# Reordering the mixer's unit on TensorE, ScalarE and VectorE in a one-core decoder layer

## What was changed

Only the order of calls changes; no instruction is added or removed.

- TensorE: the sum of the squares of projections 0 and 1 goes ahead of projection 2, projection 3 follows projection 2 at once, and the sum of projections 2 and 3 goes ahead of `next_states`.
- ScalarE: the coefficients of the next unit are scaled in quarter 1, behind the state copies, where it was quarter 0, behind the norms.
- VectorE: `residual` goes ahead of `read_out(u, 1)`, `mask(u, 0)` ahead of `inputs(u, 2)`, and inside `read_out` the `factors` step comes one pair of multiplications earlier.

```diff
@@ TensorE
                     causal_products(u, gp)
                     if more:
+                        summed(un, gn, 0)
                         projected(un, gn, 2)
-                        summed(un, gn, 0)
+                        projected(un, gn, 3)
                     mixed_states(u, gp)
                     if more:
-                        projected(un, gn, 3)
+                        summed(un, gn, 1)
                     next_states(u, gp)
-                    if more:
-                        summed(un, gn, 1)
                     mixed_values(u, gp)
@@ ScalarE
                     states(u, gp)
                     if u + 1 < NU:
+                        if gp == 1:
+                            coefs(u + 1)
                         if gp == 2:
                             decays(u + 1)
...
                         norms(un, gn)
-                    if gp == 0 and u + 1 < NU:
-                        coefs(u + 1)
@@ VectorE, read_out
+                if between is not None:
+                    factors(between)
                 for i in range(2):
                     need(scaled[i])
                     V.tensor_tensor(split(fc[:, :, i]), rows(0, 1, 2 * gp + i), twice(bc[:, gp, 2, i, :]), ALU.mult)
-                if between is not None:
-                    factors(between)
@@ VectorE, the loop over units
                 inputs(u, 1)
-                read_out(u, 1)
                 if u > 0:
                     residual(u - 1)
+                read_out(u, 1)
+                mask(u, 0)
                 inputs(u, 2)
-                mask(u, 0)
                 read_out(u, 2, n0 + 3)
```

## The computation

```python
value = silu(conv); dt = ...; kd = ...; A = exp(A_log)
bc = einsum('bti,oi->bto', value, W_bc).reshape(Bsz, Tlen, H, 4, N)
bc = bc / (sqrt(sum(bc * bc, axis=-1, keepdims=True)) + EPS)
Bz, Bx, Cz, Cx = (bc[..., 0, :], bc[..., 1, :], bc[..., 2, :], bc[..., 3, :])
def step(carry, inp):
    z, s = carry
    S = 1.0 / (1.0 + dt * k + dt * dt * A)
    z = S * (z - dt * A * s + dt * (Bz * u))
    s = s + dt * z + dt * (Bx * u)
    y = einsum('bhn,bhnd->bhd', Cz, z) + einsum('bhn,bhnd->bhd', Cx, s)
    return (z, s), y
y = (y + skip * value) * silu(gate)
return einsum('bti,oi->bto', y, W_out)
```

## Baseline

| What | Value |
|---|---|
| median of three runs | 2938.17 us |
| profiled execution, its own time and its span | 2935.39 us, 2933.6 us |
| TensorE busy, whole span | 2668.6 us (91%) |
| VectorE busy, whole span | 2012.2 us (69%) |
| ScalarE busy, whole span | 998.0 us (34%) |
| 500 to 1500 us (all mixer): mean TensorE, VectorE, ScalarE busy | 94.50%, 95.08%, 35.81% |
| output product (L773) of one unit, start of its first matmul, and of the next unit | 1009.22 us, 1111.80 us |
| two projections in a row (L680, 32 matmuls) in that unit | 7.07 us |
| one time of `factors` (L1062) to SyncE's issue of its store, in that unit | 1033.85 us to 1034.10 us |

### One profiled run, no edit

How to read it: one execution, slowest core, us unless ns; L and a number is a source line. 1 busy time by engine, 2 the same in 40 slices (tenths; PEclk the granted TensorE clock), 3 DMA queues, 4 the chain that set the end, 5 groups by cost and what they waited for, 6 DMA issues and landing times. The chain is left out here.

```text
span 2933.6 us, 88712 instructions
## 1 busy us (share of the span) xinstructions
PE 2668.6 (91%) x37140; PEld 2054.2 (70%) x37140; DVE 2012.2 (69%) x6608; ACT 998.0 (34%) x2109; POOL 266.0 (9%) x213
## 2 busy tenths in 40 slices
PE   7955999999999999999999999789989999999996
PEld 3434787887887888887788788533335667888885
DVE  8647999999999999999999999655656200111111
ACT  4633333433333343333334333133324212333332
POOL 0000000000000000000000000000000660434342
PEclk9977999999999999999999999879998999999999
DMA  8873444354244425424442542300006322777777
GB/s 283 233 208 101 106 109 106 73 132 112 72 113 109 114 65 134 115 73 106 111 113 63 139 108 69 108 20 1 1 1 235 107 96 89 208 197 208 200 203 215
DMA packets 250899, 356.09 MB, mean 121 GB/s; under 512 B 71195, under 2 KB 173612, under 8 KB 241836
## 3 DMA queue, kind: packets, MB, share of 16 engines
q1 hardware_dynamic: 230092, 325.64, 39.7%
q0 software_dynamic: 20448, 25.29, 4.0%
HBM read 263.04 MB, written 89.60 MB: 120 GB/s over the span
## 5 line engine op out<-in xcount | busy, mean ns | idle before, releaser
L680 PE MATMUL ring<-valt,wbc 128*128 128x256 f32 x4096 | 937.4, 385 | 29.2 <-DMA valt<-valt_scratch 28.3
L680 PEld LDWEIGHTS ring<-valt,wbc 128*128 128x128 f32 x4096 | 771.0, 192 | 138.3 <-issue 30.7
L843 ACT COPY bc<-ring 128x512 f32<-128x512 f32 x256 | 150.0, 586 | 956.9 <-PE ring L680 956.9
L1005 DVE TENSOR_TENSOR uu<-phi,coef 128x64 f32<-128x64 f32 x1748 | 306.0, 214 | 4.9 <-issue 0.2
L2244 DVE TENSOR_SCALAR f_yr<-fp_y,f_meta 128x256 f32<-128x256 f32 x110 | 48.8, 480 | 378.3 <-PE fp_y L2031 378.3
L1011 DVE TENSOR_TENSOR phi<-phi,uu 128x64 f32<-128x64 f32 x1748 | 305.1, 214 | 0.1
L2022 PE MATMUL fp_h<-f_xrt,f_w 128*128 128x256 f32 (+1 forms) x992 | 202.5, 358 | 14.7 <-DMA f_b<-in_b_dram 13.9
L2031 PE MATMUL fp_y<-f_w,f_hT 128*128 128x256 f32 x880 | 207.4, 388 | 9.3 <-ACT f_hT L2105 3.1
L2105 ACT ACTIVATE f_hT<-fp_h,f_b 128x256 f32<-128x256 f32 (+1 forms) x248 | 111.4, 449 | 306.0 <-PE fp_h L2022 302.7
L1901 POOL COPY f_xn<-f_gk 128x32 f32<-128x32 f32 x3 | 0.7, 242 | 2290.0 <-DVE f_rowid L2222 2286.8
L1916 POOL DMA_INDIRECT out_dram<-f_yr,f_meta x110 | 170.8, 1553 | 340.3 <-DVE f_yr L2244 230.1
(11 more groups left out here) (249 smaller groups left out, 3881.0 us busy)
## 6 DMA issues: line engine op xcount, KB each, us to landing
f_w<-in_W_dram SPq DMA_DIRECT2D x128, 512.0 KB, 4.3
coef<-par_scratch SPq DMA_DIRECT2D x128, 256.0 KB, 6.2
fb<-fac_scratch SPq DMA_DIRECT2D x256, 128.0 KB, 3.0
fc<-fac_scratch SPq DMA_DIRECT2D x256, 128.0 KB
vtok_scratch<-p_vtok SPq DMA_DIRECT2D x32, 512.0 KB, 7.9
dub<-vtok_scratch SPq DMA_DIRECT2D x16, 1024.0 KB, 6.1
pinv<-par_scratch SPq DMA_DIRECT2D x64, 256.0 KB, 4.7
xg_scratch<-f_fill SPq DMA_DIRECT2D x16, 903.0 KB, 14.7
```

The costliest lines, as they stand in the source:

```text
L680: mm = pe.matmul(ring[:, p % 2, v * UT:(v + 1) * UT], wbc[:, k, g, first + v, :], valt[:, u % 2, k, :], start=(k == 0), stop=(k == 3))
L843: nc.scalar.copy(bc[:, gp, first:first + 2, i // 2, :], o).then_inc(bc_ready, 1)
L1005: made[k] = mark(V.tensor_tensor(uu[:, :, k].rearrange("p i (g b) -> p i g b", b=B), phi[:, t, ::-1, k, :].rearrange("p i (g b) -> p i g b ...
```

## Measured

The kernel now needs 1.3% more time.

The changed kernel took 2976.69 us (median of four runs, 2966.45 to 2982.19) against 2938.17 us: a ratio of 1.0127, with a 95% interval of 1.0091 to 1.0163. It is slower; 2895 us were forecast, and the range ended at 2918 us. The profiled execution, the shortest of the four, took 2966.45 us, with a span of 2964.6 us. (From L842 on, a line of the changed kernel has a number that is one less than before, but for those that moved.)

What follows compares the result with a forecast made beforehand. The prediction took a loop through TensorE and VectorE (95% busy) as the bound; about 2.9 us saved 15 times, 43 us off 2938.17 us, gave 2895 us, range 2873 to 2918 us, with nothing counted for moving the coefficients.

Steps and rivals of the forecast that it cites:

- VectorE's part: Quarter 0: waits for norms and, ahead of inputs(2) and inputs(3), for factors; about 2.9 of 4.0 us saved, 15 times: 43 us.
- the wait for residual: TensorE's wait for residual to free yp; residual a whole read_out earlier removes it, about 2.6 us a unit.
- the 1.8 us a unit by which the sums stood right behind their squares: TensorE's sums no longer stand right behind the squares they need; 1.8 us a unit goes.
- VectorE then sets the period: After about 2.9 us a unit saved, TensorE's further savings become waiting for inputs of quarter 0.
- The norms come 4 to 6 us earlier within the unit: ScalarE's norms some 4 to 6 us earlier, so VectorE reaches the factors, moved up by 1.2 us, without a wait.
- The half-clock stretch behind the wait for residual: TensorE's stretch at 0.50 granted clock after its wait for residual; should go with that wait, no separate size.
- The way to the other side: TensorE's new wait heading quarter 0 halves both projections' rate (7.07 us), norms later, about 2950 us; no separate chance given.

## Looking back

### Why the prediction was wrong

The main cause of the loss: in its new order TensorE runs out of instructions. The outputs from the state, a sum, the next states, the outputs from the values and the turned inputs (128, 32, 64, 32 and 8 recorded matmuls, each with a weight load) now follow one another without a projection between. Of the small ones TensorE uses up 256 instructions in 2.0 us (128 matmuls of the outputs from the state took 1.99 us), while in no trace did two packets of 256 instructions start less than 3.2 us apart. TensorE stood at the edges of such packets for 84.6 us of 1000 (42 stops, each at the same place modulo 256 in its stream), against 9.4 us before, and after the longer stops ran at half clock, 71.7 us of 1000 against 23.9 us. With TensorE's order alone put back the kernel took 2895.43 us; with the changed order kept, but 128 of these matmuls replaced by 8 large ones of nearly the same time (the states are then left out of the outputs), it took 2900.63 us, and the issue rows fell from 85.1 to 15.4 us. Together these show it: the order is the same and TensorE's time for that work nearly so, and the instructions are fewer.

- *VectorE's part: three waits in quarter 0, 4.0 us a unit, of which 2.9 us go, 43 us in all.* Right, on its own. With VectorE's and ScalarE's new orders and TensorE's old one the kernel took 2895.43 us, 42.3 us less than the kernel before in the same comparison (2937.74 us), and a unit fell from 102.55 to 99.94 us; 99.7 us were implied. The waits for norms and factors fell from 39.9 to 14.3 us of 1000, or to 17.9 us with a row of 3.6 us ahead of the same inputs that names VectorE's own `hc`.
- *TensorE saves the wait for residual and the 1.8 us a unit by which the sums stood right behind their squares.* Here the prediction failed. Both waits went (23.3 and 18.3 us of 1000). But the move of projection 3 was judged by semaphores alone, as a move that only takes waits away, and what it costs in instructions was put at nothing; it measured 84.6 us of stops in 1000 us, against 9.4 us before. The projections were also the stretches that use few instructions, so that packets can catch up: one projection is 16 recorded matmuls with their weight loads, 32 instructions in 3.72 us. The old order had projection 3 between the outputs from the state and the next states; the new one has projections 2 and 3 together, 7.17 us, ahead of both. The profile before had a hint: stops put down to issue at the sums and at the outputs from the values (rows of 4.6 and 3.1 us).
- *VectorE then sets the period.* Wrong for the change as a whole; with TensorE's old order VectorE was the busier engine (972.46 us of 1000, TensorE 961.36). After the change TensorE waited for no other engine between 500 and 1500 us, and VectorE was busy for 918.71 us of 1000 where it had been for 950.85. Residual and mask, moved forward, stood and waited for a late TensorE (17.6 and 20.0 us).
- *The norms come 4 to 6 us earlier within the unit.* They did, and it was lost behind them. From the start of a unit's output product to the end of the norms that follow in quarter 0, a unit took 24.0 us on average before and 19.6 us after (units that began between 500 and 1500 us); the two slowest after, 22.5 and 23.0 us, had stops of 3.9 and 2.9 us ahead. By the next quarter's norms only 0.8 of these 4.4 us was left (48.3 us before, 47.5 us after). VectorE, earlier itself, still waited 7.9 us of 1000 for norms, against 8.0 us before.
- *The half-clock stretch behind the wait for residual goes with it.* That one went, but other stops brought half-clock time back threefold (71.7 us of 1000 against 23.9).
- *The way to the other side, 2950 us: a new wait of TensorE for VectorE at the head of quarter 0 lets the clock fall during the projections.* No such wait was there in the changed kernel. It appeared where the kernel became faster: 41.5 us of 1000, with 54.6 us at half clock, in the kernel of 2900.63 us, and did little harm there.

What stays open: the parts don't add up. TensorE's new order alone cost 0.27% (0.10 to 0.43), the other two orders together gained 1.43%, and all three lost 1.27%. With TensorE's order in place, VectorE's adds about 0.8%, and ScalarE's, for which nothing was counted, about 0.2%. Both times the half-clock time is larger, and so is the time in stops of over 2 us: 23.8 us of 1000 with TensorE's order alone, 50.3 us with all three, while the shorter stops fell from 47.0 to 34.3 us. All 15 of these long stops of the changed kernel fell where other transfers filled at least 79% of the DMA engines' time as TensorE began the 256 instructions ahead of the stop. So it may be that the other two orders moved TensorE's dense runs into the busy times of the DMA engines; no run moved the transfers, and that they are the reason isn't shown.

### What to carry to other kernels

Where an engine issues many small instructions, as TensorE does here, its order is also a schedule for its supply of instructions: count them over a run, and keep a few long ones between two dense runs, rather than collecting all dense work in one place. "Issue" idle time in the middle of a group that has no wait, ending behind a packet of the instruction queue, was the sign here. A reordering that gains on one engine should be timed apart from one on another: here 1.43% were gained and hidden by the part that looked like a free extra, which alone cost only 0.27%.

### What the runs showed of the hardware that was not expected

TensorE went on 1.2 to 1.6 us after an instruction packet had ended at each of its stops of over 0.6 us in the changed kernel between 500 and 1500 us, and always at the same place modulo 256 in its stream, give or take one. In every kernel with all its small matmuls, packets started 6.4 to 6.8 us apart on average in that stretch and never less than 3.2 us; dense small matmuls used one up in 2.0 us. Where the DMA engines were less than 60% filled, such a stop of the changed kernel ended 3.0 to 3.8 us after TensorE had begun the 256 instructions ahead of it; at the 15 stops of over 2 us, with at least 79% filled, 3.9 to 7.0 us after. A stop of 3.91 us was followed by a granted clock of 0.50, the lower of the two levels (1.2 GHz): a lack of instructions costs the engine its clock as a wait for another engine does.
